# Layer 0 main attention: the later pairs of heads get their q and k during the units, with the bias added by ScalarE in a second pass

## The chip, the cores and the metric

The program runs on all 8 cores of one Trainium2 chip, each core on its own piece of the input (512 tokens of 128 features). The time is that of the slowest core, in microseconds on the device. TensorE (PE in the rows), VectorE (DVE), ScalarE (ACT), GpSimd (POOL) and SyncE (SP) of a core each work through their own queue of instructions in order, and wait for each other on semaphores. PEld is TensorE's loading of weights.

## The reference, cut to what matters

Layer 0 of four adds two branches to its input. Both read the same layer-normed xn:

```python
q = split_heads(xn @ Wq.T + bq)          # 16 heads of 64, 512 tokens
k = split_heads(xn @ Wk.T + bk)
v = split_heads(xn @ Wv.T + bv)
q, k = q * cos + rotate_half(q) * sin, k * cos + rotate_half(k) * sin
attn = softmax(q @ k.T / 8)
main = (attn @ v) @ Wo.T + bo
x = x + main + local(xn)                 # local: two layers of windowed attention with a feed-forward part
```

The rotated halves come from weights of their own (Wqp, Wkp, bqp, bkp), so that each of q and k is two products, each with its bias, times cos and sin, added. Intermediate results are rounded to bf16 where the reference rounds them.

## The kernel before

In layer 0 every engine has two streams of work, the main attention (class `Attention`) and the local branch (two objects of `LocalLayer`, one after the other). `share` orders them once, in each engine's code: it always takes the next step of the stream that has used the smaller part of its total cost, by the lists COSTS. The local branch has a sum of 238, the main attention of 144.2: 20 projection steps of 1.6, 64 units of 1.55, 10 steps to drain, 1 end. The order within a queue is thus fixed, and an instruction that waits holds up all that stand behind it, of both streams.

The main attention handles heads in 8 pairs. A projection step m of q or k (16 of them, two for each pair) takes two products on TensorE (L447, in the two banks att_s), two copies to rot on ScalarE (L509), two bias additions (with the scale of 1/8 for q) on VectorE (L563), two multiplications by cos and sin (L567), and one addition into att_q or att_k (L571). Four more steps make v, with a bias addition on VectorE (L577). Then come 64 units, a unit being one of the 16 heads and one of 4 blocks of 128 rows: the scores on TensorE (L486), their maximum with the copy out of PSUM (L594) and the subtraction (L597) on VectorE, the exponential (L517) and the sum (L527) on ScalarE, the reciprocal on VectorE (L611, every second unit), the scaling on GpSimd (L541), a transpose by DMA, and after every fourth unit four products with v on TensorE (L475). When a pair is done, VectorE copies it out (L584) and TensorE multiplies it by Wo into the bank att_y (L494). In the step of a unit the engines work on different units, as COPY, EXP, SUM and so on say. The first unit on VectorE waits for all 16 q and k.

A local layer has first a loop over 8 pieces of q and k (called the j loop here: TensorE L721, L729, L735; ScalarE L871; VectorE L938, L946, L954; GpSimd L841, L843), then v steps (TensorE L757 and L748, VectorE L963), then 16 groups of windows (called g0 to g15: scores L773, VectorE L979 and L983, ScalarE L897 with the exponential, VectorE L987, GpSimd L853, TensorE L798, ScalarE L906, TensorE L788), then the output product L807 and a feed-forward part.

## Time and profile before

| | |
|---|---|
| time, median of 3 runs | 697.61 us (695.96 to 697.69) |
| the profiled execution's own time | 694.77 us |
| its span on the slowest core, core 1 | 693.0 us (others 688.1 to 693.0) |
| busy on core 1 | TensorE 566.4 us (82%), VectorE 507.1 (73%), ScalarE 341.4 (49%), GpSimd 280.4 (40%) |
| mean granted TensorE clock | 0.864 on core 1, 0.864 to 0.873 on all |
| layer 0 | from the start to about 283 us; its last addition (L1049) starts at 282.43 |

Busy times are shares of the whole program, and stages differ. The first local layer's j loop lies at 22 to 52 us, its groups at 69 to 107; the second one's j loop at 158 to 186, its groups at 203 to 244. The granted clock is a part of full speed, in which 1.0 is 2.4 GHz and 0.5 is 1.2 GHz. A launch's own time is 1.8 us above the span of its slowest core here.

### The profile page before, as it was taken

Reading aid. Unit: us, or ns where it says so; the run is one execution under the profiler, and the core shown is the slowest. Engines: PE = TensorE matmul, PEld = TensorE weight load, DVE = VectorE, ACT = ScalarE, POOL = GpSimd, SP = SyncE. Lnnn points to the kernel's source line nnn. Section 1 sums busy time; section 2 is a strip of 40 time slices with the busy share of each in tenths; the row PEclk is TensorE's granted clock in tenths of the full one; section 3 lists DMA queues with packets and bytes.
Section 4 is the critical chain, followed back from the end, with each engine's and each line's share of the span. In section 5 each row is a group of like instructions: output and inputs, shape, how many; then the busy total and the mean of one; then the engine's idle time right before and its main releaser. Section 6 shows DMA issues by size and latency. Waiting matters only on the chain. (4 is left out here: it accounts for less than half of the span.)

```text
span 693.0 us, 6827 instructions; the slowest of 8 cores (688.1 to 693.0 us)
## 1 busy us (share of the span) xinstructions
PE 566.4 (82%) x1761; PEld 262.4 (38%) x1761; DVE 507.1 (73%) x994; ACT 341.4 (49%) x712; POOL 280.4 (40%) x266
## 2 busy tenths in 40 slices
PE   4878887879889878789999979984888387787876
PEld 2444443324444433444445443332452133333322
DVE  3899796767676974568684635959537889999996
ACT  1437698564567984142312125541325975745530
POOL 0471344327924552000000002310001399998995
PEclk9998696989875999789899988995858689989988
DMA  8930002321132232401211000000210113231110
GB/s 259 359 136 0 1 17 46 62 52 25 37 63 40 39 68 48 148 21 47 91 45 46 0 1 0 0 1 1 66 55 2 63 61 122 68 124 56 61 57 15
DMA packets 43270, 41.64 MB, mean 60 GB/s; under 512 B 35776, under 2 KB 36032, under 8 KB 42592
## 3 DMA queue, kind: packets, MB, share of 16 engines
q1 hardware_dynamic: 43232, 41.21, 20.8%
q8 instruction: 15, 0.25, 0.2%
q14 instruction: 23, 0.19, 0.1%
HBM read 32.48 MB, written 0.33 MB: 47 GB/s over the span
## 5 line engine op out<-in xcount | busy, mean ns | idle before, releaser
L2149 DVE TENSOR_TENSOR_SCAN s_ss_st<-s_ss_da,s_banks 128x512 f32<-128x512 f32 x64 | 74.6, 1207 | 1.1
L541 POOL TENSOR_SCALAR s_exps<-s_exps,s_inv 128x512 bf16<-128x512 bf16 x64 | 45.1, 712 | 57.8 <-DVE s_inv L611 57.8
L853 POOL TENSOR_TENSOR s_loc_work<-s_loc_work,s_loc_tot 128x384 f32<-128x384 f32 x32 | 27.9, 872 | 50.7 <-DVE s_loc_tot L987 50.7
L594 DVE TENSOR_SCALAR_CACHE_REDUCE s_scores<-s_att_s 128x512 bf16<-128x512 f32 x64 | 43.5, 680 | 4.5 <-PE s_att_s L486 4.4
L2286 PE MATMUL s_banks<-s_hid,s_experts 128*128 128x512 f32 x64 | 35.5, 683 | 12.2 <-DVE s_norm_cen L2348 12.2
L268 POOL TENSOR_TENSOR s_sc_n_rstd<-s_sc_n_var,held_pack 128x4 f32<-128x4 f32 x3 | 3.0, 1006 | 102.4 <-DVE s_sc_n_var L262 102.4
L517 ACT ACTIVATE s_exps<-s_scores 128x512 bf16<-128x512 bf16 x64 | 39.9, 623 | 6.4 <-DVE s_scores L597 6.2
L2185 POOL TENSOR_TENSOR s_ss_hc<-s_ss_st,s_ss_cs 128x512 f32<-128x512 f32 x32 | 40.9, 1278 | 5.2 <-DVE s_ss_st L2149 5.2
L1387 DVE TENSOR_TENSOR s_hid<-s_gate,s_u_ps 128x512 f32<-128x512 f32 x32 | 21.9, 685 | 26.7 <-PE s_u_ps L1306 22.6
L527 ACT ACTIVATE s_junk_act<-s_exps 128x512 bf16<-128x512 bf16 x64 | 39.6, 619 | 0.1
L2190 POOL TENSOR_TENSOR s_ss_hc<-s_ss_st,s_ss_cs 128x512 f32<-128x512 f32 x31 | 39.6, 1277 | 0.0
L1999 PE MATMUL s_banks<-s_ss_hc,held_pack 128*128 128x512 f32 x64 | 35.5, 640 | 2.2 <-DVE s_ss_hc L2159 1.4
L1333 ACT ACTIVATE s_gate<-s_g_ps 128x512 f32<-128x512 f32 x32 | 18.5, 595 | 37.3 <-PE s_g_ps L1274 34.6
L2278 PE MATMUL s_banks<-xn,s_experts 128*128 128x512 f32 x64 | 34.3, 671 | 1.9 <-ACT s_hid L2315 1.9
L1274 PE MATMUL s_g_ps<-xn,s_experts 128*128 128x512 f32 x64 | 35.8, 646 | 0.0
L2315 ACT ACTIVATE s_hid<-s_banks,held_pack 128x512 f32<-128x512 f32 x32 | 21.9, 688 | 27.1 <-PE s_banks L2278 27.1
L1306 PE MATMUL s_u_ps<-s_weighted_x,s_experts 128*128 128x512 f32 x64 | 34.2, 617 | 0.8 <-DVE s_weighted_x L1380 0.8
L843 POOL TENSOR_TENSOR s_loc_rn<-s_loc_ss,held_pack 128x8 f32<-128x8 f32 x16 | 27.6, 1726 | 12.7 <-DVE s_loc_ss L938 12.7
L486 PE MATMUL s_att_s<-s_att_k,s_att_q 64*128 64x512 bf16 x64 | 25.6, 415 | 7.8 <-DVE s_scores L594 4.5
L509 ACT ACTIVATE s_rot<-s_att_s 128x512 bf16<-128x512 f32 x32 | 17.4, 596 | 28.2 <-PE s_att_s L447 26.2
L773 PE MATMUL s_loc_bank<-s_loc_k,s_loc_q 64*128 64x192 f32 x128 | 25.2, 439 | 6.6 <-DVE s_loc_work L979 5.8
L1312 PE MATMUL s_y_ps<-s_hid,s_experts 128*128 128x512 f32 x64 | 29.8, 610 | 0.0
(456 smaller groups left out, 1378.7 us busy)
## 6 DMA issues: line engine op xcount, KB each, us to landing
s_ss_cs<-held_c SPq DMA_DIRECT2D x32, 256.0 KB, 3.1
s_experts<-in_moe SPq DMA_DIRECT2D x8, 768.0 KB, 4.4
held_pack<-in_pack SPq DMA_DIRECT2D x1, 4947.5 KB, 39.4
s_experts<-in_moe SPq DMA_DIRECT2D x8, 512.0 KB, 4.7
held_pack_early<-in_pack_early SPq DMA_DIRECT2D x1, 3050.0 KB, 25.8
held_pack_early<-in_pack_early SPq DMA_DIRECT2D x1, 1357.0 KB, 8.9
held_packb<-in_packb SPq DMA_DIRECT2D x1, 1320.2 KB, 14.0
held_pack_early<-in_pack_early SPq DMA_DIRECT2D x1, 1024.0 KB, 16.4
```

The lines of the kernel that those rows point to most:

```text
L517: act.activation(self.ex[:, u % self.EXPS, :], self.sc[:, u % self.SCORES, :], ACT.Exp).then_inc(self.e_ready, 1)
L527: act.activation(self.junk_act[:, :], self.ex[:, u % self.EXPS, :], ACT.Copy, accum_out=self.stat(self.tot, u)).then_inc(self.summed_act, 1)
L541: pool.tensor_scalar(row, row, self.stat(self.inv, u), 1.0, ALU.mult, ALU.mult).then_inc(self.scaled, 1)
L594: dve.tensor_scalar(row, self.s_ps[u % 2][:, :], 1.0, MASKED, ALU.mult, ALU.max, accum_out=top).then_inc(self.s_copied, 1)
L1274: pe.matmul(self.g_ps[m % 2][:, :], self.ring[:, e % self.SLOTS, n * P:(n + 1) * P], self.k.xn[:, :], start=True, stop=True).then_inc(self ...
L1306: pe.matmul(self.u_ps[m % 2][:, :], self.ring[:, e % S, DFF + n * P:DFF + (n + 1) * P], self.xs[:, e, :], start=True, stop=True).then_inc( ...
L1999: pe.matmul(y, w("ident"), self.hc[:, j % self.HCS, 1, :], start=False, stop=(n == N_STATE - 1)).then_inc(self.ysum, 1)
L2149: dve.tensor_tensor_scan(self.st[:, r, c, way], self.da[:, u % self.DEEP, c, way], self.dbu[:, c, way], 0.0, ALU.mult, ALU.add).then_inc(s ...
L2185: pool.tensor_tensor(self.hc[:, h, 0, :], self.st[:, r, 0, :], row, ALU.mult).then_inc(self.hc0_out, 1)
L2190: pool.tensor_tensor(self.hc[:, h, 1, :], self.st[:, r, 1, :], row, ALU.mult).then_inc(self.hc1_out, 1)
L2278: pe.matmul(self.h_ps[m % 2], self.ring[:, e % S, n * P:(n + 1) * P], k.xn[:, :], start=True, stop=True).then_inc(self.h_in, 1)
L2286: ins = pe.matmul(self.y_ps, self.ring[:, e % S, DFF + c * P:DFF + (c + 1) * P], self.hid[:, e % self.PAIR, c, :], start=(c == 0), stop=(c ...
```

## The change

Only the q and k of the first pair, and v, are made ahead of the units (6 projection steps in place of 20). The two q products and two k products of each pair c from 1 to 7 are made in the window of eight units before the pair is needed, by tables: TensorE issues one of them behind the scores in steps 0, 2, 3 and 5 of the window (LATE), into the one bank att_y; ScalarE copies it out a step later and adds the bias in a second pass over the copy (COPIED, `rounded`); VectorE multiplies by cos and sin and adds in steps 4 (q) and 7 (k), ahead of its unit (ROTATED, `rotate`). The bias is scaled once at the start on VectorE (L588), and ScalarE's first copy waits for that. VectorE loses 32 bias additions, ScalarE gains 32 passes. att_y is taken by the late products until pair 7 is made, so the products with Wo start at step 56. COSTS becomes 1.2 for a projection step and 1.9 for a unit, 141.8 in all, which sets all the interleaving anew. Lines move: L509 becomes L528 (v) and L563 (q, k), L517 L544, L527 L554, L594 L619, L597 L622, L567 and L571 L651 and L655, and lines of the local layers go up by 36.

```diff
-    NP = 4 * C0 // 2 + NT
+    NP = 2 + NT
+    PAIR = 2 * NT
+    LATE = {0: 0, 2: 1, 3: 2, 5: 3}
+    COPIED = {1: 0, 3: 1, 4: 2, 6: 3}
+    ROTATED = {4: 0, 7: 1}
...
-    COSTS = [1.6] * NP + [1.55] * NU + [1.0] * OUT + [3.0]
+    COSTS = [1.2] * NP + [1.9] * NU + [1.0] * OUT + [3.0]
...
+    FIRST = 4 + 2 * NT
+    def late(self, c, m):
+        return self.FIRST + 4 * (c - 1) + m
...
-        for c in range(C0):
-            for pair in (("wq", "wqp"), ("wk", "wkp")):
-                for name in pair:
-                    product(wb(name)[:, c * P:(c + 1) * P], xn[:, :])
-                yield
+        for pair in (("wq", "wqp"), ("wk", "wkp")):
+            for name in pair:
+                product(wb(name)[:, 0:P], xn[:, :])
+            yield
...
         for i in range(self.STEPS):
-            u = i - self.OUT
-            if u >= 0 and u % (2 * NT) == 2 * NT - 1:
-                self.output(pe, u // (2 * NT))
+            for c in range(C0):
+                if i == max(self.PAIR * (c + 1) - 1 + self.OUT, self.PAIR * (C0 - 1) + c):
+                    self.output(pe, c)
...
+                c, r = i // self.PAIR + 1, i % self.PAIR
+                if c < C0 and r in self.LATE:
+                    m = self.LATE[r]
+                    if c > 1 or m:
+                        pe.wait_ge(self.proj_copied, self.late(c, m))
+                    pe.matmul(self.y_ps[:, :], wb(("wq", "wqp", "wk", "wkp")[m])[:, c * P:(c + 1) * P], xn[:, :],
+                              start=True, stop=True).then_inc(self.proj_ready, 1)
...
+                if n == 0:
+                    act.wait_ge(self.bias_ready, 5)
+                if n < 4:
+                    self.rounded(act, self.s_ps[n % 2], 0, n)
...
         for i in range(self.STEPS):
+            c, r = i // self.PAIR + 1, i % self.PAIR
+            if c < C0 and r in self.COPIED:
+                m = self.COPIED[r]
+                act.wait_ge(self.proj_ready, self.late(c, m) + 1)
+                if m % 2 == 0:
+                    act.wait_ge(self.qk_ready, 2 * (c - 1) + m // 2 + 1)
+                self.rounded(act, self.y_ps, c, m)
...
+    def rounded(self, act, bank, c, m):
+        n, r = self.late(c, m) if c else m, self.rot[m // 2][:, m % 2, :]
+        col = m * C0 + c
+        act.activation(r, bank[:, :], ACT.Copy, scale=D0 ** -0.5 if m < 2 else 1.0).then_inc(self.proj_copied, 1)
+        act.wait_ge(self.proj_copied, n + 1)
+        act.activation(r, r, ACT.Identity, bias=self.bias[:, col:col + 1],
+                       scale=1.0).then_inc(self.biased, 1)
...
             if 0 <= u < self.NU:
-                if u == 0:
-                    dve.wait_ge(self.qk_ready, 2 * C0)
...
+    def rotate(self, dve, c, which):
+        wb, r = self.k.w, self.rot[which]
+        dve.wait_ge(self.biased, 4 * c + 2 * which + 2)
+        for i in range(2):
+            ins = dve.tensor_tensor(r[:, i, :], r[:, i, :], wb("sin" if i else "cos"), ALU.mult)
+        ins.then_inc(self.rotated, 1)
+        dve.wait_ge(self.rotated, 2 * c + which + 1)
+        dst = (self.kk if which else self.q)[:, c, :]
+        dve.tensor_tensor(dst, r[:, 0, :], r[:, 1, :], ALU.add).then_inc(self.qk_ready, 1)
```

VectorE's queue at the start of the first local layer's j loop, before the change (att_q, att_k, rot and bias belong to the main attention, names with loc to the local layer):

```order
L552 CAST s_bias<-held_packb 128x8 x4
L553 CAST s_bias<-held_packb 128x1
L563 TENSOR_SCALAR s_rot<-s_rot,s_bias 128x512 x2
L567 TENSOR_TENSOR s_rot<-s_rot,held_packb 128x512 x2
L571 TENSOR_TENSOR s_att_q<-s_rot 128x512
L946 SCALAR_TENSOR_TENSOR s_loc_work<-s_loc_bank,held_pack_early 128x512
L954 SCALAR_TENSOR_TENSOR s_loc_work<-s_loc_bank,held_pack_early 128x512
```

and the same place with the change:

```order
L588 TENSOR_SCALAR s_bias<-held_packb 128x8 x4
L590 CAST s_bias<-held_packb 128x1
L651 TENSOR_TENSOR s_rot<-s_rot,held_packb 128x512 x2
L655 TENSOR_TENSOR s_att_q<-s_rot 128x512
L651 TENSOR_TENSOR s_rot<-s_rot,held_packb 128x512 x2
L655 TENSOR_TENSOR s_att_k<-s_rot 128x512
L982 SCALAR_TENSOR_TENSOR s_loc_work<-s_loc_bank,held_pack_early 128x512
L990 SCALAR_TENSOR_TENSOR s_loc_work<-s_loc_bank,held_pack_early 128x512
L601 TENSOR_TENSOR s_att_v<-s_att_v,held_packb 128x1024
L974 TENSOR_SCALAR s_loc_ss<-s_loc_bank 128x8
```

The k of pair 0 now stands ahead of the local layer's first piece; in each later round of the loop before stands one q or k step (L563, L567, L571), with the change a v step or one unit.

ScalarE's queue in a group of the first local layer, before:

```order
L888 ACTIVATE s_loc_q<-s_loc_bank 128x512
L897 ACTIVATE s_loc_work,s_loc_tot<-s_loc_work,s_loc_nm 128x192 x2
L906 ACTIVATE s_loc_work<-s_loc_bank 128x2x256
L517 ACTIVATE s_exps<-s_scores 128x512
L527 ACTIVATE s_junk_act,s_tot<-s_exps 128x512
```

and with the change:

```order
L924 ACTIVATE s_loc_q<-s_loc_bank 128x512
L933 ACTIVATE s_loc_work,s_loc_tot<-s_loc_work,s_loc_nm 128x192 x2
L942 ACTIVATE s_loc_work<-s_loc_bank 128x2x256
L563 ACTIVATE s_rot<-s_att_y 128x512
L565 ACTIVATE s_rot<-s_rot,s_bias 128x512
L544 ACTIVATE s_exps<-s_scores 128x512
L554 ACTIVATE s_junk_act,s_tot<-s_exps 128x512
```

In half of the window's steps a copy and a second pass have come in ahead of the exponential. Between the first and the last L897 of the first layer's groups stand 7 exponentials, 6 sums and 6 copies of v before, and 10 exponentials, 10 sums and 5 such double passes with the change; in the second layer's groups 12 and 12 before, and 9, 9 and 4 double passes with the change. Between these two stretches stand 34 exponentials before, and 28 with 14 double passes with the change. In GpSimd's queue, between the 8 L841 of the second layer's j loop, stand 7 scalings L541 before and 5 (as L577) with the change.

TensorE's queue at the end of the first layer's groups, before:

```order
L798 MATMUL s_loc_bank<-held_pack,s_loc_work 128x128 x4
L486 MATMUL s_att_s<-s_att_k,s_att_q 128x512
L788 MATMUL s_loc_bank<-s_loc_work,s_loc_v 64x256 x2
L788 MATMUL s_loc_bank<-s_loc_work,s_loc_v 64x128 x2
L475 MATMUL s_att_o<-s_probsT,s_att_v 64x512 x4
L486 MATMUL s_att_s<-s_att_k,s_att_q 128x512 x4
L807 MATMUL s_loc_bank<-s_loc_q,held_pack_early 128x512 x4
```

and with the change:

```order
L834 MATMUL s_loc_bank<-held_pack,s_loc_work 128x128 x4
L497 MATMUL s_att_s<-s_att_k,s_att_q 128x512
L504 MATMUL s_att_y<-xnb,held_packb 128x512
L824 MATMUL s_loc_bank<-s_loc_work,s_loc_v 64x256 x2
L824 MATMUL s_loc_bank<-s_loc_work,s_loc_v 64x128 x2
L497 MATMUL s_att_s<-s_att_k,s_att_q 128x512
L486 MATMUL s_att_o<-s_probsT,s_att_v 64x512 x4
L497 MATMUL s_att_s<-s_att_k,s_att_q 128x512 x2
L504 MATMUL s_att_y<-xnb,held_packb 128x512
L843 MATMUL s_loc_bank<-s_loc_q,held_pack_early 128x512 x4
```

Between the last scores of the groups (L773) and the output product L807 stand 7 units before, and 6 units and 3 late products with the change. At the same place of the second layer stand 8 units before, and 6 units and no late product with the change.

## Rows read from the trace of the kernel before

**Rows 1.** Busy time by stage, core 1: PE, PEld, DVE, ACT, POOL, clock, DMA.

```profile
24.00:52.00 28.00, 21.89 (x97) 11.71 (x95) 27.52 (x57) 11.34 (x21) 19.06 (x14) 1.00 0.63 219
152.00:180.00 28.00, 27.71 (x100) 13.23 (x100) 19.85 (x51) 12.42 (x31) 20.05 (x18) 0.89 0.16 32
69.00:84.00 15.00, 12.33 (x46) 5.59 (x46) 10.47 (x30) 10.39 (x30) 4.41 (x4) 0.54 0.00 1
...
87.00:110.00 23.00, 18.27 (x115) 8.89 (x113) 20.37 (x63) 21.71 (x71) 11.23 (x15) 0.94 0.12 24
...
203.00:248.00 45.00, 39.38 (x198) 19.50 (x198) 35.51 (x110) 36.88 (x121) 21.79 (x29) 0.78 0.21 39
248.00:259.00 11.00, 9.42 (x37) 3.61 (x37) 8.71 (x30) 10.01 (x26) 6.24 (x9) 1.00 0.41 84
```

**Rows 2.** VectorE in order of time (start, duration), first layer's j loop.

```profile
19.06 0.39 DVE L552 CAST s_bias<-held_packb 128x8 f32<-128x8 bf16 x4 [4.45 <-DMA held_pack_early<-in_pack_early]
...
20.20 0.76 DVE L567 TENSOR_TENSOR s_rot<-s_rot,held_packb 128x512 bf16<-128x512 bf16 x2
20.99 0.42 DVE L571 TENSOR_TENSOR s_att_q<-s_rot 128x512 bf16<-128x512 bf16 x1
...
22.00 0.74 DVE L954 SCALAR_TENSOR_TENSOR s_loc_work<-s_loc_bank,held_pack_early 128x512 f32<-128x512 f32 x1
...
50.91 0.74 DVE L954 SCALAR_TENSOR_TENSOR s_loc_work<-s_loc_bank,held_pack_early 128x512 f32<-128x512 f32 x1
```

**Rows 3.** All engines in order of time, where the first layer's groups begin.

```profile
67.12 0.59 PE L773 MATMUL s_loc_bank<-s_loc_k,s_loc_q 64*128 64x192 f32 x4 [0.51 <-DVE s_loc_k L963]
...
69.04 0.62 DVE L979 SCALAR_TENSOR_TENSOR s_loc_work<-s_loc_bank,s_loc_rn,held_pack_early 128x192 f32<-128x192 f32 x2
```

**Rows 4.** VectorE's groups of instructions, 16 to 260: busy, mean ns, idle before.

```profile
L594 DVE TENSOR_SCALAR_CACHE_REDUCE s_scores<-s_att_s 128x512 bf16<-128x512 f32 x62 | 42.2, 680 | 4.5 <-PE s_att_s L486 4.4
L597 DVE TENSOR_SCALAR s_scores<-s_scores,s_top 128x512 bf16<-128x512 bf16 x62 | 25.0, 403 | 2.2
...
L563 DVE TENSOR_SCALAR s_rot<-s_rot,s_bias 128x512 bf16<-128x512 bf16 x32 | 10.8, 378 | 0.0
```

**Rows 5.** ScalarE in order of time, within the first layer's groups.

```profile
92.75 0.60 ACT L906 ACTIVATE s_loc_work<-s_loc_bank 128x512 f32<-128x512 f32 x1
93.24 0.62 ACT L517 ACTIVATE s_exps<-s_scores 128x512 bf16<-128x512 bf16 x1
93.76 0.62 ACT L527 ACTIVATE s_junk_act<-s_exps 128x512 bf16<-128x512 bf16 x1
...
94.37 0.45 ACT L897 ACTIVATE s_loc_work<-s_loc_work,s_loc_nm 128x192 f32<-128x192 f32 x1
...
95.25 0.37 ACT L906 ACTIVATE s_loc_work<-s_loc_bank 128x256 f32<-128x256 f32 x1
```

**Rows 6.** ScalarE in layer 2: Tanh, then two Identity passes that read it.

```profile
423.14 0.69 ACT L1657 ACTIVATE s_gm_th<-s_bank,held_pack 128x512 f32<-128x512 f32 x1 [1.38 <-PE s_bank L1614]
423.86 0.72 ACT L1661 ACTIVATE s_gm_g<-s_gm_th,held_pack 128x512 f32<-128x512 f32 x1
424.49 0.71 ACT L1664 ACTIVATE s_gm_d<-s_gm_th,held_pack 128x512 f32<-128x512 f32 x1
```

**Rows 7.** L979 in each layer's groups: ns min/median/max, first and last start.

```profile
L979 DVE SCALAR_TENSOR_TENSOR s_loc_work<-s_loc_bank,s_loc_rn,held_pack_early x32: 295/408/420, 69.0 to 107.0; 128x192 f32<-128x192 f32 x32
...
L979 DVE SCALAR_TENSOR_TENSOR s_loc_work<-s_loc_bank,s_loc_rn,held_pack_early x32: 390/407/419, 203.2 to 243.5; 128x192 f32<-128x192 f32 x32
```

**Rows 8.** GpSimd's L841, second half of the second layer's j loop.

```profile
L841 POOL TENSOR_TENSOR s_loc_k<-s_loc_work x4: 1264/1270/1277, 174.8 to 185.3; 128x512 f32<-128x512 f32 x4
```

**Rows 9.** Waits of layer 0: total us, times, longest.

```profile
DVE s_inv L611 <- ACT s_junk_act L527: 20.6, 21, 2.9
```

**Rows 10.** TensorE in order of time, end of the second layer's groups.

```profile
254.86 0.37 PE L486 MATMUL s_att_s<-s_att_k,s_att_q 64*128 64x512 bf16 x1 [0.62 <-DVE s_scores L594]
255.16 2.41 PE L807 MATMUL s_loc_bank<-s_loc_q,held_pack_early 128*128 128x512 f32 x5
```

More of the change, by code:

```diff
@@ L482, in tensor @@
                 if i == 0:
-                    pe.wait_ge(self.proj_copied, n)
+                    pe.wait_ge(self.proj_copied, self.FIRST)
                 if i >= 2:
@@ L491, in output @@
     def output(self, pe, c):
+        if c == 0:
+            pe.wait_ge(self.proj_copied, self.late(C0 - 1, 3) + 1)
         pe.wait_ge(self.o_copied, c + 1)
@@ L548, in vector @@
         done = Chain(dve, self.dve_done)
-        bias, rot = self.bias, self.rot
+        bias = self.bias
         k.need(dve, "att_qk")
         for i, name in enumerate(("bq", "bqp", "bk", "bkp")):
-            dve.tensor_copy(bias[:, i * C0:(i + 1) * C0], wb(name)).then_inc(self.bias_ready, 1)
+            dve.tensor_scalar(bias[:, i * C0:(i + 1) * C0], wb(name), D0 ** -0.5 if i < 2 else 1.0, None,
+                              ALU.mult).then_inc(self.bias_ready, 1)
         dve.tensor_copy(bias[:, 4 * C0:4 * C0 + 1], wb("bo")).then_inc(self.bias_ready, 1)
@@ L556, in vector @@
             n = m - 1
[L557 to L573 removed]
+            if 0 <= n < 2:
+                self.rotate(dve, 0, n)
+            elif n >= 2:
+                t = n - 2
                 if t == 0:
@@ L580, in vector @@
         for i in range(self.STEPS):
+            c, r = i // self.PAIR + 1, i % self.PAIR
+            if c < C0 and r in self.ROTATED:
+                self.rotate(dve, c, self.ROTATED[r])
             u = i - self.HEAD_COPY
```

29 lines of the change are left out of this document (4 added, 25 removed).

## The prediction

> **What bounds the kernel now.** I began with the busy shares, which name no single engine: TensorE is busy 82% of the program. Only layer 0 changes, so I cut layer 0 into stages and looked in each for the engine without slack [rows 1]. In the first local layer's j loop it is VectorE: 27.52 of 28 us, with TensorE at 21.89. From 87 us on, in its groups, it is ScalarE: 21.71 of 23. In the second layer's j loop TensorE (27.71 of 28) and GpSimd (20.05) are both near their limit. In the second layer's groups TensorE is busy 39.38 of 45 at a granted clock of 0.78 and ScalarE 36.88. In the units alone, 248 to 259, ScalarE is busy 10.01 of 11. Then I followed single queues. On VectorE the j loop's last instruction L954 recurs from 22.00 to 50.91, that is 7 rounds of 4.13 us [rows 2]. On ScalarE a step's price is the distance from one start to the next [rows 5]: 0.49 for L906, 0.52 for the exponential, 0.61 for the sum with its read-out, 0.88 for the two L897 of a group step (94.37 to 95.25). A unit thus costs ScalarE 1.13 us; VectorE pays 0.68 + 0.085 + 0.40, about 1.17 (means of L594, with an estimated 0.09 for its read-out, and L597) [rows 4].
>
> **The new operation.** Before, no second pass over rot exists on ScalarE. Layer 2 has the same instruction: an Identity with a bias from a tile, 128x512, from SBUF to SBUF [rows 6]. Where it reads what the instruction ahead of it on ScalarE wrote, it starts 0.72 us after that one, which itself took 0.69: no overlap. The next one starts 0.62 after it. So in `rounded` the copy costs its full 0.60 (L906, the nearest copy out of PSUM [rows 5]) and some 0.03, and the Identity 0.62: 1.25 us where a copy alone cost 0.49. Below, the bound is a pass that overlaps as the sum does, 0.52; above, the full 0.72. I take 0.62 since it is the same instruction. 32 passes are 20 us for ScalarE, and VectorE loses 32 additions, 10.8 us [rows 4].
>
> One rule speaks against that trade. The Trainium skill (ScalarE: Activation LUTs, Rules for kernel authors) tells one to put additions and multiplications on VectorE, and its section What ACT_TABLE_LOAD costs gives a bias taken from a tile 280 ns + 0.833 ns for each element, less 93 ns of overlap back to back: for 512 elements an estimate of 0.61 us, to which the trace's 0.62 agrees. By the rule the sum of both engines grows by 9 us. Which of it counts is decided by the stages.
>
> **The sum, stage by stage (us).**
>
> *To the first groups: -3.8.* The start gets later. ScalarE's first copy now waits for all biases, which are ready at about 19.5 (19.06, four casts of 0.39 in all and one more) [rows 2]; behind it in ScalarE's queue stand the local layer's squares (L871), and TensorE can't issue its third product. Four double passes take 5.0, to 24.5; the rotation of k 0.76 + 0.42 [rows 2], to 25.7; then L982 and L990, which starts near 26.4 where L954 started at 22.00. From there VectorE has less in each round, and TensorE sets the pace: 21.89/28 of 4.13 is 3.2 us of work, with as many products as before. 26.4 + 7 x 3.2 = 48.8, and something is caught up in the first rounds, whose products TensorE has made ahead: 48.4 for the last one, -2.5 against 50.91 [rows 2]. The bounds are 0 (a round of 3.5 us, as GpSimd's L841 has in the second layer, 10.5 us for 3 [rows 8]) and -3.5. In the v steps VectorE's pair step of 1.8 (0.62 + 0.76 + 0.42) gives way to a unit of 1.17 three times, less one rotation of 1.18: -0.6. At the start of the groups L979 starts 1.9 after its scores [rows 3], since a pair step stands ahead of it; a unit there is shorter by 1.8 less 1.17: -0.7, with rounding up for the next scores, which wait for it.
>
> *First layer's groups: +3.4.* By the queue ScalarE does 15 pairs of L897 at 0.88, 14 L906 and 3 L888 at 0.49, 10 units at 1.13, 5 double passes at 1.25: 13.2 + 8.3 + 11.3 + 6.3 = 39.1. At the busy share it reaches from 87 to 110 (21.71/23 [rows 1]) that is 41.4; before, they took 38.0 [rows 7]. The bounds are +1.1 (no idle time) and +9.7 (the share of the second layer's groups, 0.82).
>
> *From there to the output product of the first layer: +1.3.* One unit less (1.13) and three double passes more (3.75) on ScalarE are +2.6; between 0 and that, I take half, since the product L807 stands behind units that ScalarE paces only in part.
>
> *Second layer's j loop and v steps: -1.1.* Of seven scalings on GpSimd two go. A round of 3.5 [rows 8] without its scaling falls at most to TensorE's 3.2 of the first layer, which is full here too: -0.6. For the v steps, with fewer units among them, I take -0.5, a little under the first layer's. Bounds 0 and -2.
>
> *Second layer's groups: +0.8.* By the same prices 36.8 in place of 35.2 of ScalarE's work, in 40.3 us [rows 7] in which it is not the bound: half of 1.6. Bounds 0 and +2.
>
> *Its end: -1.8.* The output product waits behind units whose scores wait for VectorE's copies [rows 10]. Of 8 units 6 are left there, without double passes: 2 x 1.13 = 2.3, less a little for five products with Wo that have moved in. Bounds 0 and -2.3.
>
> The rest, 107 to 203 us outside these places, I cost at nothing: 34 units become 28 with 14 double passes, +10.7 on ScalarE, hidden there because it is busy 15 of 32 us in the j loop; if that cover is gone, each round is 1.25 later. No DMA is added, and SyncE's transposes keep their number and order.
>
> -3.8 + 3.4 + 1.3 - 1.1 + 0.8 - 1.8 = -1.2. The profiled execution took 694.8, so 693.6; that execution lies 2.8 under the median of the runs, 697.6, so against that **696.4**. A change below 0.3%, 2.1 us, can hardly be told from none.
>
> **New waits.** VectorE's rotations in steps 4 and 7 wait for ScalarE's pass of the step before; behind them stand the unit's copy and the local scores' L979. TensorE's late products wait for the copy of the one before, as they share one bank; behind them stand local products and the transposes L798. The scores of the next pair wait for the rotation of k, one step earlier on VectorE, and are covered by that step. ScalarE's wait for the rotation of the previous pair is covered by most of a window.
>
> **Rivals.**
>
> *A larger gain, about -6: 691.6.* ScalarE keeps its queue full in the groups, as it has units to do from the start there (+1.1 in place of +3.4), the j loop runs 1 us better, and the low clock of 69 to 84 (0.54, before the units begin [rows 1]) doesn't come, with 1.3 us off the end of the first groups. For it: TensorE gets steadier work. Against: the second layer's groups have a low clock with units running.
>
> *ScalarE ties the engines together: about +6, 703.6.* VectorE already waits for ScalarE's sums 21 times, 1.0 us each [rows 9]. The change adds 14 rotations in the units, at 1.0 each. If half of them stall VectorE where the local layer waits for it, that is +7 on the sum; from 3.3 us of stalls on, four of the 14, it is slower by more than 2.1. For it: ScalarE has the least slack in the groups, and TensorE's single bank adds a second tie. Against: VectorE's reciprocal in the same step waits for ScalarE anyway, so a part of these is the same wait. The rule on VectorE and ScalarE above, taken for the whole layer, ends here too: 28 passes of 0.62 in the units are 17.4 us, of which about 6 would have to count.
>
> *The gain is given back:* the way to the groups gains 3.8 and the groups and their end lose it, with nothing at the second layer, so 697.6 + 0.9 = 698.5 at most: no change. That is the upper edge of the likeliest case.
>
> **How the numbers follow.** The likeliest case, -4 to +1.5 around -1.2, gets 0.45; a larger gain 0.26; ScalarE's ties 0.29. Of the likeliest case 0.15 lies beyond -2.1 us and 0.30 within. Faster: 0.26 + 0.15 = 0.41; same 0.30; slower 0.29. The range leaves 1 in 10 out at each side: 690 to 703; for the likeliest case alone it is 693.6 to 699.1.
>
> **What would show it.** In the profile after: L990 of the j loop at rounds of 3.2 us and its last one near 48.4; the first L1015 near 65; ScalarE's Identity of 0.7 us starting 0.63 after its copy; ScalarE over 90% busy between the first and last L1015, 41 us apart; L843 of the second layer 2 us sooner after its last scores than before. It would be wrong if VectorE shows long waits at L651, TensorE at L504, or if the granted clock falls where it was high.

## The result and the profile after

The changed kernel takes **713.97 us** (712.13 to 717.24, 10 runs) where the kernel before takes 697.26 (694.81 to 702.56, 10 runs): a ratio of 1.0249, 95% interval 1.0221 to 1.0277. It is slower by 16.7 us. The forecast was 696.4, with 690 to 703 as its range. In some executions, of either kernel, the cores of one die run at a lower clock and take some per cent longer; all intervals here leave those executions out, and where no interval is given too few were left.

The profiled execution took 714.85 us. Nearly all of the loss is in layer 0: its last addition starts 17.5 us later, and the rest of the program takes 410.5 us in place of 409.1 (medians over the cores). The table gives, for each stage of layer 0, the median over the eight cores of its length, read from the first or last start of one line on each core (as in [rows 7]). After the change, for core 1, first the local layer's j loop and its two stretches of groups (first and last start, which answer [rows 2] and [rows 7]):

```profile
L990 DVE SCALAR_TENSOR_TENSOR s_loc_work<-s_loc_bank,held_pack_early x8: 733/742/743, 26.8 to 49.5; 128x512 f32<-128x512 f32 x8
...
L1015 DVE SCALAR_TENSOR_TENSOR s_loc_work<-s_loc_bank,s_loc_rn,held_pack_early x32: 390/409/419, 69.3 to 116.0; 128x192 f32<-128x192 f32 x32
...
L1015 DVE SCALAR_TENSOR_TENSOR s_loc_work<-s_loc_bank,s_loc_rn,held_pack_early x32: 294/410/419, 216.9 to 262.8; 128x192 f32<-128x192 f32 x32
```

| stage of layer 0 (us) | before | after | measured | forecast |
|---|---|---|---|---|
| to the j loop's last L954 (now L990) | 51.0 | 49.5 | -1.5 | -2.5 |
| on to the first L979 (now L1015): v steps | 18.1 | 20.0 | +1.9 | -1.3 |
| first groups, first to last L979 | 38.1 | 46.2 | **+8.1** | +3.4 |
| to the output product L807 (now L843) | 13.2 | 14.5 | +1.3 | +1.3 |
| to the first local layer's end (L1004) | 28.7 | 31.9 | +3.2 | 0 |
| second j loop and v steps | 54.1 | 53.6 | -0.5 | -1.1 |
| second groups | 40.2 | 45.8 | **+5.6** | +0.8 |
| to its output product | 11.7 | 9.9 | -1.8 | -1.8 |
| to the end of layer 0 (L1049) | 27.3 | 27.1 | -0.2 | 0 |
| layer 0's last addition starts at | 282.1 | 299.6 | +17.5 | -1.2 |

(Medians of stages need not add up to the median of the end.) The busy shares by stage, core 1, with the columns of [rows 1]:

```profile
59.00:69.00 10.00, 7.72 (x39) 4.12 (x37) 7.37 (x22) 9.19 (x20) 3.11 (x4) 1.00 0.13 27
...
69.30:116.50 47.20, 41.83 (x185) 20.21 (x185) 34.80 (x102) 36.45 (x112) 18.17 (x23) 0.67 0.15 29
...
217.00:263.30 46.30, 38.24 (x177) 18.66 (x178) 35.67 (x103) 35.70 (x109) 18.61 (x24) 0.71 0.14 29
263.30:272.70 9.40, 8.69 (x46) 3.46 (x45) 6.65 (x21) 9.01 (x26) 4.53 (x6) 1.00 0.19 40
```

In the groups, which lost most, no engine but TensorE at a low clock is near full: ScalarE is busy 36.45 of 47.2 us, 0.77, where the forecast had it at 0.94. So it is not ScalarE's rate alone that sets the length there, although its queue has grown. Nor was it full before the change: over the whole of these groups its share was 0.82, 31.11 of 38.00 us (the kernel before, core 1):

```profile
69.00:107.00 38.00, 30.94 (x172) 15.73 (x173) 31.55 (x94) 31.11 (x97) 15.53 (x18) 0.82 0.06 12
```

ScalarE's new instructions cost what was forecast. At the start (start, duration):

```profile
19.90 0.60 ACT L563 ACTIVATE s_rot<-s_att_s 128x512 bf16<-128x512 f32 x1 [9.44 <-DVE s_bias L590]
20.53 0.72 ACT L565 ACTIVATE s_rot<-s_rot,s_bias 128x512 bf16<-128x512 bf16 x1
21.16 0.58 ACT L563 ACTIVATE s_rot<-s_att_s 128x512 bf16<-128x512 f32 x1
...
24.88 0.58 ACT L907 ACTIVATE s_loc_work<-s_loc_bank 128x512 f32<-128x512 f32 x1
```

The pass starts 0.63 after its copy, the next copy 0.63 after the pass; the four double passes end at 24.9 where 24.5 was forecast, and L990 starts at 26.80 (forecast 26.4). The waits for the late work itself are short (core 1, total us, times, longest; the first line is VectorE's wait for ScalarE's sums):

```profile
DVE s_inv L636 <- ACT s_junk_act L554: 28.2, 19, 7.0
...
PEld s_att_s L497 <- DVE s_att_k L655: 5.1, 4, 2.0
PEld s_att_y L504 <- ACT s_rot L563: 1.6, 3, 1.2
PE s_att_y L504 <- ACT s_rot L563: 0.9, 1, 0.9
```

VectorE's rotations (L651) wait 4.0 us in all for ScalarE, and both of these waits are at the start. VectorE's waits for the sums, which now stand behind the late copies and passes in ScalarE's queue, have grown, from 20.6 [rows 9] to 28.2 us. In the groups one sees such stretches as this one of core 4, with the instructions of VectorE and ScalarE that bear on it and TensorE's L809, the scores of the next group:

```profile
81.00 0.15 DVE L1023 RECIPROCAL s_loc_tot<-s_loc_tot 128x2 f32<-128x2 f32 x1
81.07 1.37 DVE L651 TENSOR_TENSOR s_rot<-s_rot,held_packb 128x512 bf16<-128x512 bf16 x2
...
81.86 0.59 ACT L563 ACTIVATE s_rot<-s_att_y 128x512 bf16<-128x512 f32 x1
...
82.47 0.42 DVE L655 TENSOR_TENSOR s_att_q<-s_rot 128x512 bf16<-128x512 bf16 x1
82.49 0.72 ACT L565 ACTIVATE s_rot<-s_rot,s_bias 128x512 bf16<-128x512 bf16 x1
...
82.81 0.68 DVE L619 TENSOR_SCALAR_CACHE_REDUCE s_scores<-s_att_s 128x512 bf16<-128x512 f32 x1
83.11 0.61 ACT L544 ACTIVATE s_exps<-s_scores 128x512 bf16<-128x512 bf16 x1
...
84.25 0.44 ACT L933 ACTIVATE s_loc_work<-s_loc_work,s_loc_nm 128x192 f32<-128x192 f32 x1
84.38 0.17 DVE L636 RECIPROCAL s_inv<-s_tot 128x2 f32<-128x2 bf16 x1 [0.48 <-ACT s_junk_act L554]
84.46 0.74 DVE L1015 SCALAR_TENSOR_TENSOR s_loc_work<-s_loc_bank,s_loc_rn,held_pack_early 128x192 f32<-128x192 f32 x2
...
85.25 0.59 PE L809 MATMUL s_loc_bank<-s_loc_k,s_loc_q 64*128 64x192 f32 x4 [1.99 <-DVE s_loc_work L1015]
```

A group goes round through all engines: VectorE's L1015, ScalarE's L933, VectorE's L1023, GpSimd, TensorE, ScalarE's L942, TensorE again. Here 3.4 us of attention work stand on VectorE between L1023 and the next L1015, and 2.4 us on ScalarE ahead of L933; TensorE waits 1.99. So an added instruction can make the round longer although no queue is full. One stretch doesn't show how much of the loss comes about so; the experiments ask that. VectorE's rotations take longer in the units, too: the two L651 here 1.37 us, where the forecast had 0.76 [rows 2]. On core 1 the 28 late L651 and 14 late L655 keep VectorE busy 14.96 and 8.22 us, 1.66 a rotation in place of 1.18.

### The profile page after: what moved, and what is told of

Read it like the earlier page. It is cut to its first block and busy times, and to the rows that moved or that the text cites. A ratio compares the mean times of both kernels' runs of the same rounds, so it can differ in the third digit from the quotient of the medians.

```text
span 713.0 us, 6826 instructions; the slowest of 8 cores (706.2 to 713.0 us)
## 1 busy us (share of the span) xinstructions
PE 581.7 (82%) x1761; PEld 268.4 (38%) x1761; DVE 498.2 (70%) x962; ACT 363.3 (51%) x744; POOL 281.1 (39%) x266
## 3 DMA queue, kind: packets, MB, share of 16 engines
q1 hardware_dynamic: 43232, 41.21, 23.2%
## 5 line engine op out<-in xcount | busy, mean ns | idle before, releaser
L577 POOL TENSOR_SCALAR s_exps<-s_exps,s_inv 128x512 bf16<-128x512 bf16 x64 | 46.1, 727 | 79.3 <-DVE s_inv L636 79.3
L889 POOL TENSOR_TENSOR s_loc_work<-s_loc_work,s_loc_tot 128x384 f32<-128x384 f32 x32 | 26.9, 842 | 46.2 <-DVE s_loc_tot L1023 46.2
L619 DVE TENSOR_SCALAR_CACHE_REDUCE s_scores<-s_att_s 128x512 bf16<-128x512 f32 x64 | 43.5, 679 | 1.1 <-POOL s_loc_k L877 0.7
L544 ACT ACTIVATE s_exps<-s_scores 128x512 bf16<-128x512 bf16 x64 | 39.6, 618 | 4.5 <-DVE s_scores L622 4.2
L554 ACT ACTIVATE s_junk_act<-s_exps 128x512 bf16<-128x512 bf16 x64 | 39.4, 616 | 0.1
L1369 ACT ACTIVATE s_gate<-s_g_ps 128x512 f32<-128x512 f32 x32 | 18.5, 595 | 38.8 <-PE s_g_ps L1310 36.0
L809 PE MATMUL s_loc_bank<-s_loc_k,s_loc_q 64*128 64x192 f32 x128 | 27.0, 476 | 10.3 <-DVE s_loc_work L1015 9.1
L497 PE MATMUL s_att_s<-s_att_k,s_att_q 64*128 64x512 bf16 x64 | 27.8, 435 | 7.5 <-DVE s_scores L619 4.3
L1015 DVE SCALAR_TENSOR_TENSOR s_loc_work<-s_loc_bank,s_loc_rn,held_pack_early 128x192 f32<-128x192 f32 x64 | 23.5, 409 | 11.3 <-PE s_loc_bank L809 11.1
L933 ACT ACTIVATE s_loc_work<-s_loc_work,s_loc_nm 128x192 f32<-128x192 f32 x64 | 28.3, 444 | 4.6 <-DVE s_loc_nm L1019 4.3
L834 PE MATMUL s_loc_bank<-held_pack,s_loc_work 128*128 128x128 f32 x112 | 26.7, 373 | 3.8 <-POOL s_loc_work L889 3.8
## 6 DMA issues: line engine op xcount, KB each, us to landing
held_packb<-in_packb SPq DMA_DIRECT2D x1, 1320.2 KB, 14.3
```

Of the source, the lines that this page charges most:

```text
L544: act.activation(self.ex[:, u % self.EXPS, :], self.sc[:, u % self.SCORES, :], ACT.Exp).then_inc(self.e_ready, 1)
L554: act.activation(self.junk_act[:, :], self.ex[:, u % self.EXPS, :], ACT.Copy, accum_out=self.stat(self.tot, u)).then_inc(self.summed_act, 1)
L577: pool.tensor_scalar(row, row, self.stat(self.inv, u), 1.0, ALU.mult, ALU.mult).then_inc(self.scaled, 1)
L619: dve.tensor_scalar(row, self.s_ps[u % 2][:, :], 1.0, MASKED, ALU.mult, ALU.max, accum_out=top).then_inc(self.s_copied, 1)
```

## The experiments

The theories: **A**, the second pass costs (ScalarE's time); **B**, it is the place, late work within the units, whatever adds the bias; **C**, the granted clock by itself; **D**, the new waits. The number compared is the start of layer 0's last addition, median over the cores of the profiled run (282.1 before, 299.6 changed). It comes from one execution, in which the cores differ by some us (296.6 to 301.5 in the changed kernel), so differences of 1 or 2 us say little. Ratios are to the kernel before.

**bias_on_vector.** In the changed kernel, `rounded` loses its second activation, ScalarE's first copy its wait, and `rotate` adds the bias:

```diff
+        m = 2 * which + 1
+        dve.wait_ge(self.proj_copied, (self.late(c, m) if c else m) + 1)
+        for i in range(2):
+            col = (2 * which + i) * C0 + c
+            dve.tensor_scalar(r[:, i, :], r[:, i, :], self.bias[:, col:col + 1], None, ALU.add).then_inc(self.biased, 1)
         dve.wait_ge(self.biased, 4 * c + 2 * which + 2)
```

> The changed kernel with one part undone: q and k of pairs 1 to 7 are still made during the units, but ScalarE only copies and VectorE adds the bias again, two additions ahead of the two multiplications (about 0.6 us for both), and ScalarE's first copy no longer waits for the biases. Changed kernel: 714.0, kernel before: 697.3. Theory A (the second pass on ScalarE, 28 x 0.73 = 20 us within the units, is what lengthens the groups of windows): most of it goes, less some 14 x 0.6 = 8 us on VectorE of which half counts; 703 to 706, the first layer's groups (first to last L979) 40 to 43 us where they took 46.7. Rival B (that rotations and late products stand in the groups at all, wherever the bias is added): 712 to 718. Rival C (the granted clock in the groups, 0.67 against 0.82, by itself): the time follows the clock, whatever the bias does.

Measured: layer 0 ends at 294.8 (-4.8); 3.1 of this is gained by the end of the first j loop (46.4 for 49.5), and 1.7 behind it, where the units are; groups 44.1 and 46.5; 711.6 us. Nearer to B.

**no_second_pass.** Without the pass and without any bias on q and k; the first copy's wait stays:

```diff
-        act.wait_ge(self.proj_copied, n + 1)
-        act.activation(r, r, ACT.Identity, bias=self.bias[:, col:col + 1],
-                       scale=1.0).then_inc(self.biased, 1)
...
-        dve.wait_ge(self.biased, 4 * c + 2 * which + 2)
+        m = 2 * which + 1
+        dve.wait_ge(self.proj_copied, (self.late(c, m) if c else m) + 1)
```

> The changed kernel without the second pass and without any bias on q and k (this part of the computation is left out); everything else, the waits on the biases too, stays. Theory A (the second pass): ScalarE loses 28 x 0.73 us in the units and 700 to 703 comes out, the first layer's groups at 39 to 41 us and the second's at 41 to 42. Rival B (placement): 710 to 713, groups at 44 to 46. Rival C (the clock): between them, with the groups' length in step with their granted clock.

Measured: 289.8; groups 42.8 and 44.2; ratio 1.0126 (1.001 to 1.0242). By layer 0's end the pass costs 9.8 us, and 7.7 remain against before: A and B both hold in part.

**early_second_pass.** In the kernel before, with all q and k ahead of the units:

```diff
+                    act.activation(r, self.s_ps[n % 2][:, :], ACT.Copy,
+                                   scale=1.0 if m % 2 else D0 ** -0.5).then_inc(self.proj_copied, 1)
+                    act.wait_ge(self.proj_copied, n + 1)
+                    act.activation(r, r, ACT.Identity, bias=self.bias[:, col:col + 1], scale=1.0).then_inc(self.biased, 1)
```

> The other part alone: the kernel before, all q and k ahead of the units as there, but with the bias added by ScalarE's second pass. Where VectorE was full (3.93 of 4 us in each round of the first j loop) it loses 0.6 us a round, and ScalarE goes from 1.7 of 4 to about 3.2. Theories A and B (the harm is in the units, where ScalarE or the ring of engines has no slack): faster than before, the rounds at 3.5 us, 8 x 0.6 us less what the later start costs (2 to 4 us): 693 to 696. If the second pass is harmful by itself (ScalarE's squares wait behind it): 698 to 704.

Measured: 287.0, ratio 1.0092 (1.0061 to 1.0122); the expectation for A and B fails. The j loop itself gains (26.2 for 28.9 us), but the start loses 2.3 and the v steps 3.7, where ScalarE is now full (core 3):

```profile
60.00:72.00 12.00, 7.88 (x39) 4.33 (x39) 7.11 (x18) 11.77 (x21) 0.00 (x0) 1.00 0.00 0
```

**two_pairs_early.** The changed kernel with two pairs ahead of the units and each later pair one window sooner:

```diff
-    NP = 2 + NT
+    NP = 4 + NT
...
-                c, r = i // self.PAIR + 1, i % self.PAIR
+                c, r = i // self.PAIR + 2, i % self.PAIR
```

> The changed kernel with pair 1 made ahead of the units too, and each later pair one window of eight units sooner than in the changed kernel, so that scores never wait for the rotation of their own pair (in the changed kernel TensorE's scores wait 5.9 us in 5 places for it). The work in a unit stays the same, up to the last window but one. Rival D (these waits hold TensorE's queue and with it the ring): 706 to 709. Theories A and B: 711 to 714, as only the wait goes and the start is some 2 us later, given back where the last windows have no late work.

Measured: 299.4, 1.0205 (1.0147 to 1.0263), no difference from the changed kernel's 1.0249 that can be told, where D had 706 to 709 us. So these waits aren't what the kernel's time hangs on. But the cores are far apart: two end layer 0 at 288, with a clock of 0.91 in the second j loop, six at 297 to 302 with 0.74 to 0.78, so that a gain of some us would not show.

**no_late_work.** The late blocks of all three engines are taken out of `tensor`, `scalar` and `vector`, and scores read one pair:

```diff
-                pe.matmul(self.s_ps[i % 2][:, :], self.q[lo:lo + D0, h // 2, t * P:(t + 1) * P],
-                          self.kk[lo:lo + D0, h // 2, :], start=True, stop=True).then_inc(self.s_ready, 1)
+                pe.matmul(self.s_ps[i % 2][:, :], self.q[lo:lo + D0, C0 - 1, t * P:(t + 1) * P],
+                          self.kk[lo:lo + D0, C0 - 1, :], start=True, stop=True).then_inc(self.s_ready, 1)
```

> The changed kernel without any late work: pairs 1 to 7 are not made at all, and all scores read pair 0 (the computation of the other pairs' q and k is left out, and all bias). What stays of the change is the order: 6 projection steps, units spread over the whole layer, 10 in the first groups. Layer 0's last addition, median of the cores: 282.1 before, 299.6 with the change, 289.8 without the second pass. If the units' new places cost the time (theory U), the groups stay near 42 and 43 us and layer 0 ends at 284 to 288. If the late work costs it (theory W), the groups fall to 37 to 39 and 39 to 40 us, and layer 0 ends at 272 to 277, since the early work is gone too.

Measured: 266.3, groups 39.4 and 38.8 us, 0.9766 (0.9693 to 0.9839). The units' new places are not what costs; the late work costs 33.3 us.

**late_products_only.** As that, with TensorE's 28 late products, which wait for no copy:

```diff
+                c, r = i // self.PAIR + 1, i % self.PAIR
+                if c < C0 and r in self.LATE:
+                    m = self.LATE[r]
+                    pe.matmul(self.y_ps[:, :], wb(("wq", "wqp", "wk", "wkp")[m])[:, c * P:(c + 1) * P], xn[:, :],
+                              start=True, stop=True).then_inc(self.proj_ready, 1)
```

> The changed kernel where of the late work only TensorE's 28 products stay; ScalarE doesn't copy them, VectorE doesn't rotate, all scores read pair 0 (the other pairs' q and k are left out). Layer 0 ended at 266.3 without any late work and at 280.1 with products and copies, 13.8 us for 28 products of 0.39 and 28 copies of 0.5. If TensorE's queue pays (theory P: 28 x 0.39 = 11 us): 274 to 278. If ScalarE's copies pay (theory Q, 28 x 0.5 = 14 us in a ring that is held up by each): 267 to 270.

Measured: 266.4 (+0.1). TensorE's products cost next to nothing.

**no_rotation.** With ScalarE's copies too, the first of each two straight into att_q or att_k:

```diff
+        if c and m % 2 == 0:
+            r = (self.kk if m else self.q)[:, c, :]
         act.activation(r, bank[:, :], ACT.Copy, scale=D0 ** -0.5 if m < 2 else 1.0).then_inc(self.proj_copied, 1)
```

> The changed kernel without second pass and without rotation for pairs 1 to 7: TensorE makes the late products, ScalarE copies them (the first of each two straight to att_q or att_k), VectorE does nothing for them (cos, sin and bias are left out). Theory R (VectorE's 14 rotations of 1.2 us and more stand in the ring of the groups): groups 39 to 40 and 41 to 42 us where they take 42.8 and 44.2 with rotations, layer 0 ends at 281 to 284. Rival P (late products and copies on TensorE and ScalarE, and the low clock they meet): 42 and 44 us stay, end at 287 to 290.

Measured: 280.1; groups 43.5 and 41.6; 0.9967 (0.9929 to 1.0004). By these ends the copies cost 13.7 us, and VectorE's rotations 9.7 (289.8 less 280.1). Two cores had a low clock here (0.71 to 0.85 nearly throughout) and end at 287; the other six end at 276.6 to 280.5, median 279.6. The end is what theory R had, the first groups what P had.

**untied_copies.** late_products_only, with 28 copies that no other engine waits for:

```diff
+                act.activation(self.rot[1][:, 0, :], self.rot[0][:, 0, :], ACT.Copy).then_inc(self.biased, 1)
```

> As with TensorE's late products alone (layer 0 ends at 266.4), plus 28 copies of 128x512 by ScalarE in the same steps as the changed kernel's, but from SBUF to SBUF, of the same tile each time, for which nobody waits and which wait for nobody (the other pairs' q and k are left out). The tied copies of the products cost 13.7 us (280.1). If ScalarE's time itself costs (theory Q): each copy costs about its 0.5 us, 278 to 281. If the ties cost (TensorE's next product waits for the copy in the one bank, the pair's scores for the last one): 267 to 271.

Measured: 280.7, 14.3 us more than with the products alone. ScalarE's row for them, and its share in the first groups, core 1:

```profile
L537 ACT ACTIVATE s_rot<-s_rot 128x512 bf16<-128x512 bf16 x28 | 17.4, 622 | 0.0
```

```profile
67.00:108.50 41.50, 36.25 (x184) 17.52 (x185) 31.04 (x95) 33.00 (x104) 17.57 (x23) 0.79 0.20 33
```

28 copies of 0.52 from start to start are 14.6 us. That 14.3 come out at the end is luck, as the median stands between two groups of cores. Cores 2, 3, 6 and 7 end at 282.4 to 284.2, with a clock of 0.75 to 0.79 in the second j loop and its v steps; two cores of no_late_work, which has no copy at all, show that clock there too (0.75) and end 11 us behind the others. Cores 0, 1, 4 and 5, at 0.87 to 0.90 (0.90 to 0.93 without the copies), end at 274.2 to 279.0, median 277.2. The second j loop and its v steps on cores 5 and 6, and on core 2 of no_late_work:

```profile
147.00:198.10 51.10, 44.65 (x178) 22.82 (x177) 33.44 (x88) 29.43 (x68) 32.59 (x31) 0.90 0.18 36
...
148.60:203.70 55.10, 51.37 (x178) 26.04 (x178) 34.41 (x88) 29.34 (x67) 32.73 (x31) 0.75 0.17 34
...
141.60:195.70 54.10, 49.63 (x170) 24.84 (x170) 35.27 (x86) 24.66 (x58) 31.87 (x30) 0.75 0.17 35
```

So the copies cost about 11 us, three quarters of their length, with no tie to another engine and ScalarE busy 0.80 of the time. On core 0, whose clock in the groups stayed nearly as high as without the copies, it is 8. Tied to TensorE's products they cost 13.2 on the six cores of no_rotation named above: that leaves about 2 us for D, less than cores differ by.

**late_one_pass.** The changed kernel with the bias in the copy (so the product isn't rounded to bf16 ahead of the bias):

```diff
-        act.activation(r, bank[:, :], ACT.Copy, scale=D0 ** -0.5 if m < 2 else 1.0).then_inc(self.proj_copied, 1)
+        act.activation(r, bank[:, :], ACT.Identity, bias=self.bias[:, col:col + 1],
+                       scale=D0 ** -0.5 if m < 2 else 1.0).then_inc(self.proj_copied, 1)
```

> The changed kernel with the bias in the copy itself, one pass of ScalarE of about 0.69 us in place of two of 1.25 in all. Without any bias layer 0 ended at 289.8. Theory: the second pass as an instruction of its own is what costs, the bias as an operand nothing: 290 to 292, 704 to 708 in all. Rival: an Identity with a bias is the cost: 295 and more.

Measured: 290.4, 1.0121 (1.0084 to 1.0159): a bias as an operand adds 0.6 us to 289.8, which is nothing beside the spread of its cores (285.1 to 295.4); the pass as an instruction adds 9.8.

**early_one_pass.** The same in the kernel before:

```diff
+                    act.activation(r, self.s_ps[n % 2][:, :], ACT.Identity, bias=self.bias[:, col:col + 1],
+                                   scale=1.0 if m % 2 else D0 ** -0.5).then_inc(self.proj_copied, 1)
...
-                act.activation(dst, self.s_ps[n % 2][:, :], ACT.Copy).then_inc(self.proj_copied, 1)
```

> The kernel before with q and k of all pairs ahead of the units, and the bias and the 1/8 added by ScalarE in the copy itself, in one pass (the product is not rounded to bf16 ahead of the bias). With two passes there, ScalarE was full in the v steps (11.8 of 12 us) and layer 0 ended 4.9 us later. With one, ScalarE pays 0.1 us more for each copy than before and VectorE 0.6 less for each step. If full ScalarE was the reason: rounds of the j loop at 3.6 to 3.7 us, v steps as before or 1 us shorter, 2 us later at the start: 279 to 281 for the end of layer 0, 694.5 to 696.5 in all. If taking the additions off VectorE has no use there: 282 to 285, 697 to 700.

Measured: 275.4, 0.991 (0.9881 to 0.9938), better than expected (the v steps fall from 18.1 to 15.2). It leaves out a rounding, so it is no version of the kernel, but it shows what the second pass costs there: 11.6 us (287.0 less 275.4).

**late_work_behind.** In the changed kernel the late blocks of `scalar` and `vector` move from the start of each step to its end (here `vector`):

```diff
-            c, r = i // self.PAIR + 1, i % self.PAIR
-            if c < C0 and r in self.ROTATED:
-                self.rotate(dve, c, self.ROTATED[r])
             u = i - self.HEAD_COPY
...
                 dve.reciprocal(self.stat(self.inv, u - 1, 2), self.stat(self.tot, u - 1, 2)).then_inc(self.inv_ready, 1)
+            c, r = i // self.PAIR + 1, i % self.PAIR
+            if c < C0 and r in self.ROTATED:
+                self.rotate(dve, c, self.ROTATED[r])
             yield
```

> The changed kernel, all its work kept, but in each step ScalarE's copy and second pass stand behind the exponential and the sum, and VectorE's rotation behind the unit's copy, subtraction and reciprocal, where both stand ahead of them in the changed kernel. If the place within the step costs (exponential and scores held up): 4 to 8 us less than the 299.6 us at which layer 0 ends there. If only the amount of work in each engine's queue counts: 298 to 301.

Measured: 295.4 (-4.2), 1.0206 (1.0139 to 1.0273): at the lower edge of what the place within the step was to bring. Most of the loss stays.

**no_early_work.** The kernel before, where the steps of pairs 1 to 7 stay in the order and hold nothing:

```diff
-                for name in pair:
+                for name in pair if c == 0 else ():
...
-            for i in range(2):
-                n = 2 * m + i
+            for i in range(2) if m < 2 or m >= 2 * C0 else ():
+                n = 2 * m + i - (0 if m < 2 else 4 * C0 - 4)
...
-            if 0 <= n < 2 * C0:
+            if 0 <= n < 2:
```

> The kernel before with pairs 1 to 7 not made at all (their q and k are left out, all scores read pair 0), in the order and at the costs of before. Layer 0 ended at 282.1 with them. This gives what the same work costs ahead of the units: late it cost 33.3 us (299.6 less 266.3). If early work fills time that is free: 276 to 280. If it costs its own time at the start: 262 to 270, and the two places differ by 15 us or so.

Measured: 271.4. The work of pairs 1 to 7 costs 10.7 us ahead of the units and 33.3 within them (23.5 without the pass). The order by itself is 5.1 us better with the change (266.3 for 271.4); 33.3 - 10.7 - 5.1 is the whole loss of 17.5.

**second_pass_in_j_loop.** early_second_pass, but only where VectorE was full and ScalarE was not:

```diff
+    PASSED = range(2, 9)
...
+                    if m in self.PASSED:
+                        act.wait_ge(self.proj_copied, n + 1)
+                        act.activation(r, r, ACT.Identity, bias=self.bias[:, col:col + 1],
+                                       scale=1.0).then_inc(self.biased, 1)
```

> The kernel before, with ScalarE's second pass only for the 7 early steps 2 to 8, which fall in the first local layer's j loop, where VectorE was full and ScalarE had half its time free; the first two steps and those from 9 on have the bias on VectorE as before, so ScalarE is not full in the v steps and nothing waits longer at the start. With the pass in all 16 steps the j loop took 26.2 in place of 28.9 us, and the start and the v steps lost 2.3 and 3.7. If that is all, layer 0 ends 2 to 3 us sooner than before, 279 to 280, 694.5 to 696 in all. If a low clock later takes it back (as one did in two runs behind the first layer's output product, 2.8 us): 281 to 283, no change.

Measured: 279.4, ratio 0.9968 (0.9951 to 0.9986), about 695.2 us: a little faster than both kernels, with all of the computation.

**half_pass_in_j_loop.** The same, for one of each two products:

```diff
-                    if m in self.PASSED:
+                    if m in self.PASSED and i:
```

> The kernel before, with ScalarE's second pass in the steps 2 to 8 for the second of each step's two products only; VectorE adds the bias to the first. With both on ScalarE layer 0 ended at 279.4 and the rounds of the j loop were 3.77 us, since VectorE waited for the pass (10 us in 11 places where all steps had it). If that wait set the rounds: 3.6 to 3.7 us, layer 0 at 278 to 279, 0.5 to 1 us less than there. If VectorE's own work sets them: 3.9, layer 0 at 280 to 281.

Measured: rounds of 4.0 us, 282.4. This fits VectorE's own work as what sets the rounds, and the gain needs both passes; the expectation of 3.9 and 280 to 281 was still too good.

**before_half_sums, after_half_sums.** In either kernel 32 sums go from ScalarE to VectorE:

```diff
-    ACT_SUMS = (0, 1)
+    ACT_SUMS = (0,)
```

> The kernel before with every second unit's sum on VectorE in place of ScalarE: 32 sums of 0.61 us leave ScalarE (19.5 us), 32 reductions of an estimated 0.4 to 0.77 us come to VectorE (13 to 25 us). If ScalarE's time in the units costs its full length, as 28 copies did (14 us for 14 us of copies), and VectorE's about half, as the rotations did (9.7 us for 17.6 us): -19.5 + 7 to 12, layer 0 ends at 270 to 276 in place of 282.1, 685 to 692 in all. If the two engines weigh the same in the units of before: 280 to 290.

> The changed kernel with every second unit's sum on VectorE: ScalarE, which has 35 us more to do in the units there than without late work, gives 19.5 us back. If ScalarE's time is what sets the length of the units: layer 0 ends at 284 to 292 in place of 299.6. If VectorE's time weighs as much there: 298 to 306.

Measured: 287.2 from the kernel before (+5.1), 1.0068 (1.0048 to 1.0087); 294.8 from the changed one (-4.8), 1.023 (1.0205 to 1.0254). That interval overlaps the changed kernel's own, 1.0221 to 1.0277, so in the kernel's time no gain is shown. A sum costs VectorE 0.676 + 0.085 us, 24.4 in all, and ScalarE saves 19.5. In the kernel before, VectorE's time weighs at least as much; in the changed one ScalarE's is the dearer, by layer 0's end. The gain of 6 to 12 expected from the kernel before fails: what a microsecond of an engine costs isn't the same in both kernels.

So by layer 0's end in the profiled executions the steps are: order alone 266.3; TensorE's products +0.1; ScalarE's copies +13.7; VectorE's rotations +9.7; ScalarE's second passes +9.8; 299.6. The span of the median core, over the same executions as the intervals, gives other sizes: 673.3, 675.5, 685.9, 699.1 and 709.5, that is +2, +10, +13 and +10. The last three are clear by both; their sizes are known to some 4 us.

Theory C isn't needed for the sign, but has a part. In one and the same profiled run of the changed kernel, core 4's first groups differ from the others'. First core 1, then core 4, 69.5 to 116 us, and core 4's first and last L1015:

```profile
69.50:116.00 46.50, 41.33 (x183) 20.09 (x184) 34.13 (x100) 35.75 (x109) 17.67 (x23) 0.67 0.16 29
```

```profile
69.50:116.00 46.50, 36.04 (x189) 17.37 (x190) 37.34 (x109) 39.20 (x118) 20.18 (x26) 0.85 0.16 32
```

```profile
L1015 DVE SCALAR_TENSOR_TENSOR s_loc_work<-s_loc_bank,s_loc_rn,held_pack_early x32: 389/409/419, 70.4 to 113.5; 128x192 f32<-128x192 f32 x32
```

Core 4 has the higher clock, a mean of 0.85 (of levels 1.0 and 0.5), and takes 43.1 us, core 1 has 0.67 and takes 46.7. So up to 3.6 of the 8.1 us go with the clock, and 5 come at a clock as high as before (0.82). What made the clock fall on one core and not on the other was not settled.

## Why the prediction was wrong

The forecast had no change, with a small gain; the kernel is slower by 16.7 us, outside the range.

- **The start and the j loop** went nearly as told: 26.8 for 26.4, 49.5 for 48.4 us. The double pass costs 1.24 to 1.26 for 1.25.
- **The step that failed** is the pricing of ScalarE's work by its busy share: "The rest, 107 to 203 us outside these places, I cost at nothing: [...] +10.7 on ScalarE, hidden there because it is busy 15 of 32 us". Idle time of ScalarE did not hide the work added to it: in untied_copies 28 copies cost about three quarters of their length at a busy share of 0.80, and the late work as a whole costs 33.3 us. The stage that was set to 0 lost 3.2, of which 2.9 go without the passes (29.0 in no_second_pass).
- **The first groups, +3.4**, rest on the same step: 39.1 us of ScalarE's work at a share of 0.94 gave 41.4; measured 46.2 at 0.77. The 0.94 was read from 87 to 110 only; over the whole of these groups the share was 0.82 before the change, and at that the sum gives its own upper bound, +9.7. The rotations, 1.66 us of VectorE each, have no term in it. **The second groups, +0.8**, "half, in which it is not the bound", lost 5.6 although three units had moved out of them.
- **The v steps, -1.3**, lost 1.9. ScalarE had become nearly full there (9.19 of 10 us), but that is the smaller part: without the passes they still take 19.3 us, and 16.9 without the rotations. The step there is the term for the rotations, one of 1.18; on core 1 there are two, of 2.2 and 1.6 us:

```profile
50.12 0.74 DVE L651 TENSOR_TENSOR s_rot<-s_rot,held_packb 128x512 bf16<-128x512 bf16 x2
50.90 1.38 DVE L655 TENSOR_TENSOR s_att_q<-s_rot 128x512 bf16<-128x512 bf16 x1
...
63.27 0.89 DVE L651 TENSOR_TENSOR s_rot<-s_rot,held_packb 128x512 bf16<-128x512 bf16 x2
64.19 0.72 DVE L655 TENSOR_TENSOR s_att_k<-s_rot 128x512 bf16<-128x512 bf16 x1
```

- **The ends of the groups**, +1.3 and -1.8, came as told in number. The reasons aren't shown by it: without the passes, and with the same units there, the second end takes 12.4 us in place of 9.9.
- **The rival on ScalarE's ties** had the sign with 0.29, and half a mechanism: VectorE's waits at the rotation, on which its +7 rested, are 4.0 us, all at the start, though its waits for ScalarE's sums grew by 7.6. Its time, 703.6, was 10 us short as well. Its last sentence came nearer: of 17.4 us of passes about 6 would have to count, and by experiment the passes cost 9.8 and the copies 11 to 14. The rule of the Trainium skill (ScalarE: Activation LUTs, Rules for kernel authors) that additions belong on VectorE has some support here: with bias_on_vector 4.8 us come back, 1.7 of them in the units. In the j loop, where VectorE was full, the trace goes against it: the same pass there gains 2.7.
- What the change removes ahead of the units was worth 10.7 us (no_early_work), against 33.3 for the same work in the units; no stage of the forecast had asked for either.
- **A sign that was named** did come: the clock fell where it had been high, in the first groups from 0.82 to between 0.67 and 0.78 on seven of the eight cores.

Open is why each kind of late work costs a part of its length: copies 11 to 14 of 14.6 us, rotations 10 to 13 of 23.2, passes about 10 of 17.6 (28 of 0.63). How much of each is the longer round and how much the lower clock was not separated; between executions and cores with the same instructions the clock in the first groups differs by more than between the steps (0.63 to 0.84 over the cores of no_second_pass).

## What to carry to other kernels

Where the work goes round through several engines in order, a busy share below one is not room: price an added instruction at a good part of its length (here from about half to nearly the whole), and look for the engine whose time counts by adding untied copies. Compare cores at like clocks when you read the answer. Work moved off a queue that is full in one stage must go to a stage and an engine with idle time that no chain runs through; here only the passes of seven projection steps, in the j loop, paid. A pass over data that the instruction ahead of it has just written starts only when that one is done (0.63 us behind a copy of 0.60); a bias as an operand of the copy cost nothing that could be told.

## What was not expected of the hardware

TensorE's 28 added products cost next to nothing (266.4 for 266.3 at layer 0's end) though its mean busy share in the groups is the highest of all engines, 0.89 with the change. Cores of one execution, with the same instructions, differ by 3.6 us in one stretch, with granted clocks of 0.67 and 0.85. VectorE's L655, 0.42 us where no GpSimd instruction ran beside it, took up to 1.38 beside one (core 1; L651 0.42 and up to 1.48). All that took long did so beside GpSimd; no run here tests why.
